# Decoder layer: scores right behind the values' product, the residual a step later, and the first cross scores inside self attention

**Profile.** How to read it: one execution, slowest core, us unless ns; L and a number is a source line. 1 busy time by engine, 2 the same in 40 slices (tenths; PEclk the granted TensorE clock), 3 DMA queues, 4 the chain that set the end, 5 groups by cost and what they waited for, 6 DMA issues and landing times.

```text
span 753.0 us, 17627 instructions
## 1 busy us (share of the span) xinstructions
PE 679.8 (90%) x4632; PEld 460.6 (61%) x4633; DVE 505.9 (67%) x1647; ACT 286.2 (38%) x597; POOL 389.7 (52%) x510
## 2 busy tenths in 40 slices
PE   5899986788999999887999999999999999999764
PEld 3666664365657667554666766666666666666421
DVE  5688785599888888646566666666666666666426
ACT  2666762355565674630222222222222222222103
POOL 5144433126777766773466655665566555555220
PEclk9999997798899999999999999999999999999888
DMA  8633330125462622233598888888888899987874
GB/s 237 188 121 119 120 119 1 32 90 185 150 208 77 215 79 99 83 118 117 135 218 195 204 207 218 197 219 205 204 220 201 213 196 207 197 205 129 244 202 162
DMA packets 96715, 123.02 MB, mean 163 GB/s; under 512 B 11040, under 2 KB 76800, under 8 KB 96512
## 3 DMA queue, kind: packets, MB, share of 16 engines
q1 hardware_dynamic: 38608, 56.76, 22.5%
q0 software_dynamic: 23616, 30.69, 22.0%
q10 hardware_dynamic: 34416, 34.66, 17.0%
HBM read 71.33 MB, written 50.73 MB: 162 GB/s over the span
## 4 chain that ended last, share of the span: by engine, by line
PE 73%; DVE 11%; issue 5%; DMA 4%; ACT 3%; SPq 2%; DVEq 1%; POOL 0%; POOLq 0%; ACTq 0%
PE ps L969 20%; PE ps L988 14%; PE ps L979 6%; PE ps L845 4%; PE ps L814 4%; PE ps L959 4%; PE ps L834 3%; PE ps L854 3%; PE ps L823 3%; PE ps L698 3%; PE ps L786 2%; PE ps L729 2%; DMA reg_v<-acc_d 2%; DMA acc_d<-reg_q,toks 1%; PE ps L746 1%
## 5 line engine op out<-in xcount | busy, mean ns | idle before, releaser
L504 POOL DMA_INDIRECT acc_d<-reg_q,toks x132 | 207.8, 1574 | 165.9 <-DVE reg_q L1323 146.5
L969 PE MATMUL ps<-wring,reg_q 128*128 x528 | 179.5, 463 | 1.7 <-DVE reg_q L1293 1.7
L988 PE MATMUL ps<-wring,reg_q 88*128 x528 | 136.8, 381 | 0.6 <-ACT reg_q L663 0.6
L988 PEld LDWEIGHTS ps<-wring,reg_q 88*128 88x128 f32 x528 | 99.9, 190 | 37.0 <-issue 5.1
L483 POOL DMA_INDIRECT rows_d<-x_sb,slot x96 | 93.6, 975 | 38.2 <-issue 27.3
L969 PEld LDWEIGHTS ps<-wring,reg_q 128*128 128x128 f32 x528 | 90.8, 192 | 30.1 <-issue 2.4
L663 ACT ACTIVATE reg_q<-ps 88x256 f32<-88x256 f32 x132 | 50.2, 380 | 135.1 <-PE ps L979 115.1
L667 ACT ACTIVATE reg_q<-ps 128x176 f32<-128x176 f32 x132 | 41.9, 318 | 139.6 <-PE ps L969 139.6
L1293 DVE COPY reg_q<-ps 128x256 f32<-128x256 f32 x132 | 56.1, 425 | 49.8 <-PE ps L959 44.1
L1323 DVE TENSOR_SCALAR reg_q<-ps,wcol 128x256 f32<-128x256 f32 x132 | 63.9, 484 | 32.5 <-PE ps L988 32.2
L1303 DVE TENSOR_TENSOR reg_q<-reg_q,ps 128x176 f32<-128x176 f32 x132 | 44.7, 338 | 48.8 <-ACT reg_q L667 48.3
(11 more groups left out here) (201 smaller groups left out, 1039.4 us busy)
## 6 DMA issues: line engine op xcount, KB each, us to landing
wring<-in_wgu SPq DMA_DIRECT2D x64, 352.0 KB
reg_q<-rows_d ACTq DMA_DIRECT2D x134, 136.0 KB, 3.2
wring<-in_wdn SPq DMA_DIRECT2D x64, 176.0 KB
rows_d<-pad ACTq DMA_DIRECT2D x4, 2176.0 KB, 8.9
acc_d<-pad ACTq DMA_DIRECT2D x4, 1664.0 KB, 8.9
reg_qk<-in_ctxT SPq DMA_DIRECT2D x256, 8.0 KB
reg_qk<-acc_d SPq DMA_DIRECT2D x8, 512.0 KB, 8.6
acc_d<-reg_q,toks POOLq DMA_INDIRECT x132, 4.7
```

What stands on the lines that cost most here:

```text
L504: g.indirect_dma_start(out=acc_d[:, :], out_offset=bass.IndirectOffsetOnAxis(ap=toks[:, q:q + 1], axis=0), in_=y_sb[:, q, :], in_offset=No ...
L969: last = mm(ps[:, 2 + r, 0:2 * F], xgT[:, r, c * P:(c + 1) * P], wring[:, bass.ds(w_slot * W_SLOT + c * 2 * F, 2 * F)], start=(c == 0), st ...
L988: last = mm(ps[:, 6 + r, 0:D], actT[0:FH, r, c * P:(c + 1) * P], wring[0:FH, bass.ds(slots[0] * W_SLOT + WGU + c * D, D)], start=(c == 0), ...
```

**Timings so far.**

| what | before |
|---|---|
| time, median of 3 runs | 757.01 us (756.37 to 758.55) |
| the profiled execution: its time, its span | 754.79 us, 753.0 us |
| busy over the span: PE, DVE, ACT, POOL | 90%, 67%, 38%, 52% |
| values' products (L757): second tile, third from last, last | start at 34.17, 113.50, 125.46 us |
| one values' product (L757), one tile's scores (L746) on TensorE | 1.13, 1.09 us |
| bias (L1078), query block (L1085, every second step), mask (L1105) on VectorE | 1.21, 1.28, 1.23 us |
| residual (L1115), its two statistics (L1117, L1119) on VectorE | 0.42, 0.43, 0.18 us |

**Reference program.**

```python
x = layernorm(x + self_attention(x))           # 32 x 64 tokens, D = 256, 16 heads of 16; alibi, tanh cap at 30, causal softmax
x = layernorm(x + cross_attention(x, ctx, ctx))  # 32 query heads of 8 on 8 key/value heads, 64 context rows of 64
x = layernorm(x + moe(x))                      # 64 experts (256 -> 2 x 176 -> 256), 6 per token, and a shared one of 352
```

**Change tried.** TensorE's step i now makes the scores of tile i + 2 right behind the values' product; keys, queries and values are made a step earlier (the loop starts at -5). VectorE does the residual and the statistics of tile i - 1 at the start of step i, then the context of tile i, then the bias of tile i + 2. In the last steps of self attention, TensorE turns the rows of tiles 0 and 1 into banks 2 and 3 and makes the cross scores of tile 0 there; VectorE and ScalarE do that tile's softmax. Cross attention starts at step 0.

```diff
             # ScalarE
             def self_step(i, r):
...
+                if i == NT - 3:
+                    for j in range(2):
+                        sc.wait_ge(x1_t, j + 1)
+                        a.activation(x1T[:, j, :, :].rearrange("p c t -> p (c t)"), ps[:, 2 + j, 0:D], ACT.Copy).then_inc(x1_ev, 1)
+                if i >= NT - 1:
+                    cross_exp(0, 0, i - (NT - 1))
+                if there(i, 5) and i % 2:
+                    keys_in((i + 5) // 2)
                 if there(i, 4) and i % 2 == 0:
-                    keys_in((i + 4) // 2)
-                if there(i, 3) and i % 2:
-                    queries_in((i + 3) // 2)
-                if there(i, 3):
-                    v_in(i + 3)
+                    queries_in((i + 4) // 2)
+                if there(i, 4):
+                    v_in(i + 4)
...
-            for i in range(-4, NT + 1):
+            for i in range(-5, NT + 1):
                 self_step(i, i % 2)
...
-            tiles(sc, cross_step, 2, 2)
+            tiles(sc, cross_step, 0, 2)
             # TensorE
             def self_step(i, r):
...
                     last.then_inc(pv_mm, 1)
+                if there(i, 2):
+                    scores_of(i + 2)
+                if i == NT - 3:
+                    pe.wait_ge(x1_done, 2)
+                    pe.wait_ge(qk_ev, EV * NT // 2)
+                    pe.wait_ge(qk_dve, NT // 2)
+                    pe.wait_ge(v_ev, 2 * NT)
+                    for j in range(2):
+                        for c in range(KC):
+                            last = pe.transpose(ps[:, 2 + j, c * P:(c + 1) * P], x_sb[:, j, c * P:(c + 1) * P], ident[:])
+                        last.then_inc(x1_t, 1)
+                if i == NT - 2:
+                    pe.wait_ge(x1_ev, 2)
+                    scores(0, 0, 0)
+                if i == NT - 1:
+                    scores(0, 0, 1)
+                if there(i, 5) and i % 2:
+                    keys_of((i + 5) // 2)
                 if there(i, 4) and i % 2 == 0:
-                    keys_of((i + 4) // 2)
-                if there(i, 3) and i % 2:
-                    queries_of((i + 3) // 2)
+                    queries_of((i + 4) // 2)
...
-                if there(i, 3):
-                    values_of(i + 3)
+                if there(i, 4):
+                    values_of(i + 4)
...
                     last.then_inc(o_mm, 1)
-                if there(i, 2):
-                    scores_of(i + 2)
-
-            for i in range(-4, NT):
+
+            for i in range(-5, NT):
                 self_step(i, i % 2)
+            pe.wait_ge(biased, NT)
+            scores(1, 1, 0)
             pe.wait_ge(ctx_n, NT)
-            pe.wait_ge(biased, NT)
...
-            tiles(pe, cross_step, 2, 2)
+            tiles(pe, cross_step, 0, 2)
             # VectorE
             def self_step(i, r):
-                if there(i, 1):
-                    j, q = i + 1, 1 - r
+                if there(i, -1):
+                    j = i - 1
+                    ve.wait_ge(o_mm, j + 1)
+                    ve.wait_ge(relc, 2 + j // GROUP)
+                    v.tensor_tensor(res[:, 0, :], ps[:, 7, 0:D], x_sb[:, j, 0:D], ALU.add).then_inc(o_res, 1)
...
+                    v.bn_aggr(lmv[:], lstats[:]).then_inc(ln_stat, 1)
+                if there(i):
+                    ve.wait_ge(pv_mm, i + 1)
...
+                if there(i, 2):
+                    j, q = i + 2, r
                     ve.wait_ge(sc_mm, j + 1)
                     wait(ve, pv_mm, j - 1)
                     v.tensor_tensor(prob[:, q, :].rearrange("p (c g n) -> p g c n", c=KC, g=2),
...
-                if there(i, 2) and i % 2 == 0:
-                    p = (i + 2) // 2
+                if there(i, 3) and i % 2:
+                    p = (i + 3) // 2
...
-                if there(i):
-                    ve.wait_ge(o_mm, i + 1)
...
-                    v.bn_aggr(lmv[:], lstats[:]).then_inc(ln_stat, 1)
+                if NT - 2 <= i < NT:
+                    softmax_in(0, 0, i - (NT - 2))
...
-            tiles(ve, cross_step, 2, 2)
+            tiles(ve, cross_step, 0, 2)
```

More of the change, by code:

```diff
@@ L128, in decoder @@
         xT_ps, rk_ps, lg_ps = ps[:, 7, 0:D], ps[:, 7, 0:2 * NE], ps[:, 7, 0:NE]
-        def x1T_ps(i):
-            return ps[:, 6 + i, 0:D] if isinstance(i, int) and i < 0 else xT_ps
         x_sb = sb("x_sb", [P, NT, ROW])
@@ L550, in pad_rows, with cross_exp @@
                 sc.dma_start(pad_at[:, e, :], pad[:].unsqueeze(1).to_broadcast([P, NE // 4, ROW])).then_inc(pads, 16)
+            def cross_exp(i, r, c):
+                sc.wait_ge(xs_sub, i * KC + c + 1)
+                a.activation(xprob[:, r, c, :], xprob[:, r, c, :], ACT.Exp, scale=XD ** -0.5).then_inc(xs_exp, 1)
             def self_step(i, r):
@@ L580, in _ @@
                     pad_rows(i // 3)
-            def cross_exp(i, r, c):
-                sc.wait_ge(xs_sub, i * KC + c + 1)
-                a.activation(xprob[:, r, c, :], xprob[:, r, c, :], ACT.Exp, scale=XD ** -0.5).then_inc(xs_exp, 1)
             def cross_evict(i, c):
@@ L617, in cross_step @@
                     wait(sc, xs_mm, (j - 1) * KC)
-                    a.activation(x1T[:, r, :, :].rearrange("p c t -> p (c t)"), x1T_ps(i), ACT.Copy).then_inc(x1_ev, 1)
+                    a.activation(x1T[:, r, :, :].rearrange("p c t -> p (c t)"), xT_ps, ACT.Copy).then_inc(x1_ev, 1)
                 if there(i):
@@ L748, in scores_of, with scores @@
                 last.then_inc(sc_mm, 1)
+            def scores(i, r, c):
+                if c == 0:
+                    pe.wait_ge(xk_in[r], ((i - r) // 2 + 1) * 256 if isinstance(i, int) else (i - r) * 128 + 256)
+                    pe.wait_ge(x1_ev, i + 1)
+                wait(pe, xs_sub, (i - 1) * KC + c + 1 if i else c)
+                if c == 1:
+                    n, f = shared_at(i - 1)
+                    if 0 <= f < 3:
+                        pe.wait_ge(sh_in, n * 3 + f + 1)
+                    elif f == 3:
+                        pe.wait_ge(sd_ev, n * 2 + 2)
+                for g in range(2):
+                    half = slice(g * RT, (g + 1) * RT)
+                    for b in range(2):
+                        t = slice(b * S, (b + 1) * S)
+                        last = mm(ps[t, (2 * c if i else 2) + g, :], x1T[half, r, c, t], xkeys[r][half, c, :, t],
+                                  start=True, stop=True)
+                last.then_inc(xs_mm, 1)
             def self_step(i, r):
@@ L906, in cross_step @@
                     for c in range(KC):
-                        last = pe.transpose(x1T_ps(i)[:, c * P:(c + 1) * P], x_sb[:, j, c * P:(c + 1) * P], ident[:])
+                        last = pe.transpose(xT_ps[:, c * P:(c + 1) * P], x_sb[:, j, c * P:(c + 1) * P], ident[:])
                     last.then_inc(x1_t, 1)
@@ L1071, in with_bias, with softmax_in @@
                 v.tensor_tensor(rows, rows, bo_sb[:].unsqueeze(1).to_broadcast([P, GROUP, D]), ALU.add).then_inc(relc, 1)
-            def self_step(i, r):
-                if there(i, 1):
-                    j, q = i + 1, 1 - r
+            def softmax_in(i, r, c):
+                ve.wait_ge(xs_mm, i * KC + c + 1)
+                if not (isinstance(i, int) and i < 2):
+                    ve.wait_ge(xp_t, (i - 2) * KC + c + 1)
+                wait(ve, xs_sub, i * KC + (c - 1))
+                bank = 2 * c if i else 2
+                s = ps[:, bank:bank + 2, :].rearrange("p a (h t) -> p (a h) t", t=S)
+                v.tensor_reduce(xmax[:, c, :], s, AX, ALU.max).then_inc(xs_max, 1)
+                ve.wait_ge(xs_max, i * KC + c + 1)
+                v.tensor_tensor(xprob[:, r, c, :].rearrange("p (h t) -> p h t", t=S), s,
+                                xmax[:, c, :].unsqueeze(2).to_broadcast([P, HC, S]), ALU.subtract).then_inc(xs_sub, 1)
+            def self_step(i, r):
+                if there(i, -1):
[3 more added lines that the diff above has]
+                    v.tensor_tensor(res[:, 0, :], ps[:, 7, 0:D], x_sb[:, j, 0:D], ALU.add).then_inc(o_res, 1)
+                    ve.wait_ge(o_res, j + 1)
+                    v.bn_stats(lstats[:], res[:, 0, :]).then_inc(ln_part, 1)
+                    ve.wait_ge(ln_part, j + 1)
+                    v.bn_aggr(lmv[:], lstats[:]).then_inc(ln_stat, 1)
+                if there(i):
+                    ve.wait_ge(pv_mm, i + 1)
+                    wait(ve, ctx_t, i - 1)
+                    cp = ps[:, 4 + r, 0:8 * 34].rearrange("p (j b e) -> p j b e", j=8, b=2)
+                    v.reciprocal(crec[:, r, :, :], cp[:, :, :, HD:HD + 1].rearrange("p j b e -> p j (b e)")).then_inc(ctx_rec, 1)
+                    ve.wait_ge(ctx_rec, i + 1)
+                    v.tensor_tensor(ctxn[:, r, :].rearrange("p (b j e) -> p j b e", b=2, j=8), cp[:, :, :, 0:HD],
+                                    crec[:, r, :, :].unsqueeze(3).to_broadcast([P, 8, 2, HD]), ALU.mult).then_inc(ctx_n, 1)
+                if there(i, 2):
+                    j, q = i + 2, r
```

**Forecast.** TensorE was taken as nearly the bound in self attention, busy 18.35 of 20 us. The terms 4 - 1 + 7 = 10 us took 757.0 to 747.0 us, between 741.0 and 753.0, with chance 0.85 of faster.

**After the run.** The kernel now needs 0.84% more time.

The changed kernel took 763.13 us (median of 6 runs, 758.52 to 770.61) against 755.54 us of the kernel before in the same set of runs: ratio 1.0084, 95% interval [1.0049, 1.0119]. The ratio leaves out the run of 770.61 us, which ran slower than the others at a lower clock. The change makes the kernel 0.8% slower, where 747.0 us was forecast. The profiled execution took 761.05 us with a span of 759.3 us, 6.3 us more than the span of before.

What follows compares the result with a forecast made beforehand.

Steps and rivals of the forecast that it cites:

- the body: Self attention's steps: scores fill TensorE's gap before the context transpose, bias comes a step early; 4 us won of 6.6 at most.
- the start: Filling of the self attention loop: the extra step at the start costs 1 us.
- the seam: Self to cross attention: two cross steps fall away, tile 0's softmax goes into the last self steps; 7 us won.
- the softmax now stands ahead of residuals: VectorE's order at the passage into cross attention: given, with the last normalization's wait, for counting 7 us and not 10.
- The way to slower that I named: Thinner last self steps keep the clock at 1.2 GHz through the first two or three cross steps; about 762 us, slower 0.06.

**Why the prediction was wrong.**

The forecast was a sum: 4 us won in the body of self attention, 1 us lost at the start, 7 us won at the seam, where self attention passes into cross attention. The two profiled executions differ by +7.22 us up to the second values' product, -3.65 us from there to the last one, +0.77 us from there to the end of cross attention and +1.96 us in the experts, 6.3 us in all. So the loss itself arises at the start, and the gain that was to outweigh it is missing at the seam; of the 16 us between forecast and trace the seam is the largest part, 7.8 us, and the start the next, 6.2 us.

The main cause, then: in the last steps of self attention VectorE waits for GpSimd's reciprocal root with the cross softmax behind it in its order, 7.84 us in three waits, and TensorE is left idle for 3.25 and 3.55 us, so the seam wins nothing. With only the three normalizations moved behind the softmax, the changed kernel went from 763.13 us (ratio to before 1.0084 [1.0049, 1.0119]) to 748.70 us (0.9911 [0.9871, 0.9951]). From the last values' product to tile 1's cross output it took 33.44 us before and 34.45 us in the changed kernel; with the last of the three normalizations moved it took 28.21 us, with all three 22.30 us. The second cause is the late start: with the output bias made a step earlier the kernel took 754.73 us (0.9974 [0.9933, 1.0014]).

- **The body, forecast at 4 us: near in size, right in part in its mechanism.** From the second to the last values' product it took 87.64 us instead of 91.29, 3.65 us less. Scores in the gap behind the values' product and a bias a step early were to spare TensorE idle time; its idle time between these marks fell from 11.86 to 9.25 us, 2.61 us. The other 1.04 us is busy time: with everything made a step earlier, one tile's values (1.03 us) and one set of queries (1.99 us) are made ahead of the second product and no longer behind it, while turns and scores of cross attention (0.66 and 1.09 us) have come in. So part of this gain is paid for at the start.
- **The start, forecast at 1 us of loss: mis-sized.** It was 4.26 us at the first values' product and 7.22 us at the second. I counted the added step but not VectorE's order in it: tile 0's mask stands behind the query block, the output bias and the rows' bias, though its exp had been done 4 us earlier, and TensorE idled 2.91 us for it. Not all of the 7.22 us is the order's: in the profiled execution half clock followed the idling (1.93 us for a product of 1.13) and the second product came 9.10 us behind the first, but with the cross scores and softmax put back into cross attention's own steps, the same start and the same idling were followed by full clock, and the second product came 5.95 us behind the first. Over the changed kernel and the three made from it that keep this start, the first product lay 4.3 to 5.9 us behind that of before. Made a step earlier, the output bias let the second product start at 34.27 us, as before (35.93 us in the kernel that had the last normalization moved too).
- **The seam, forecast at 7 us of gain: the step that failed.** I counted one wait for the last normalization (3.07 us in the trace before) and took the first turn on TensorE as the mark. That mark did come sooner: 11.09 us behind the last values' product instead of 16.56. But what follows it hangs on tile 1's softmax on VectorE, and this started 15.89 us behind that product instead of 16.68, a gain of 0.8 us. The sentence "the softmax now stands ahead of residuals" saw half of it: the residual a step later puts the start and the end of a normalization into the same step. In the body the bias, the query block and the mask fill GpSimd's time, all but waits of at most 1.03 us; in the last steps bias and query block are gone, and VectorE waits 2.29, 2.47 and 3.08 us. Two such waits, 4.7 us, stood in the kernel before too. The softmax that was moved forward fills none of them: each half stands behind one wait and ahead of the residual that starts the next. With the normalizations behind the softmax it fills them, and 1.7 us of waits are left from 116 to 146 us.
- **That the new order and the seam's new work clash is shown.** The seam's work on the old order took 750.82 us (0.9886 [0.9808, 0.9964]); VectorE waited 0.7 us for GpSimd there from 116 to 146 us, against 9.5 us with both. The new order without it took 757.89 us (1.0035 [0.9996, 1.0075]), with 9.4 us of such waits. If the two did not touch each other, the ratios would multiply to 0.992, and their upper ends to 1.0039; both together measured 1.0084 [1.0049, 1.0119]. Whether the order alone loses less than both together is not shown: those two intervals overlap.
- **The way to slower that I named, about 762 us by a low clock in the first cross steps, came with a chance of 0.06, and about its time was measured; that is luck.** Matmuls did run at half clock from 148.9 to about 162 us, and tile 0's to tile 1's output took 10.75 us instead of 8.20. But the kernel before ran at half clock too, from 123.5 to about 146 us: over 120 to 160 us the granted clock was 0.74 before and 0.77 in the changed kernel, so the low clock moved and added nothing to the loss there. With the three waits gone, the same thin steps had 0.96 over that stretch, so thin steps as such do not force it. That idling brings it down was not tried by itself, and at the start the same 2.91 us was followed by half clock in one kernel and by full clock in another. The Trainium skill, "TensorE: Matmul & The Clock Gate", in the section on the clock gate, says that the throttled state is the default and that activity releases it; the rows at the seam agree: from 140 to 160 us the granted clock was 0.67 with the idling and 0.91 without the three waits.

What stays open: the gains do not add. Moving the last normalization alone took the kernel to 754.14 us (ratio 1.0001), the earlier output bias alone to 754.73 us (0.9974), and both to 751.36 us (0.9997 [0.9955, 1.0038]), not the 745 to 748 that two separate losses would give. Up to tile 1's cross output the trace of the kernel with both is 12.4 us ahead of the changed kernel; then it shows low clock, 0.67 and 0.73, from 160 to 200 us, but why the clock fell there was not tried. Of the 6.3 us between the two profiled spans, 2.0 us arise within the experts' part, which the change leaves as it was; this too was not traced to a cause, and executions of one kernel differ by more than that (the kernel before took 751.83 to 758.55 us).

**What to carry to other kernels.**

When an engine's order is rotated, look at each pair of instructions with another engine's work between them, and count what still stands between the two in the first and in the last steps, where the pipeline is thin: what is hidden in the body is a bare wait there. Take as the mark of a seam not the first instruction that comes sooner, but the one on which the next ones hang. A gain in the body of a short loop (here 3.65 us over 14 steps) is soon lost by a fill that is a few instructions longer; and where work was only moved ahead of the loop, its part of that gain is no gain.

**What the runs showed of the hardware.**

GpSimd's small operations became longer under VectorE's mask. In the changed kernel the timeline shows:

```profile
126.92 1.22 DVE L1142 TENSOR_TENSOR prob<-prob,mask 128x1024 f32<-128x1024 f32 x1
127.05 1.30 POOL L108 TENSOR_SCALAR ltmp<-lrs,ltmp 128x1 f32<-128x1 f32 x1
```

This 128x1 operation took 0.34 us where no such instruction of VectorE ran beside it, and here it ended at 128.35, just behind the mask's end at 128.14. Under the bias, which has one input in PSUM, it took 0.34 us (at 121.59, beside the bias from 121.47 to 122.68). Between 20 and 146 us its longest was 1.30 us in the changed kernel, and 0.34 us both before and with the seam on the old order, where the mask does not fall into the normalization. There another 128x1 operation of the same chain was lengthened in the same way by the rows' bias, a sum of two SBUF inputs: it took 1.07 us instead of 0.19 at 40.59 us in the kernel before. So the new order lengthens the wait that it also lays bare: from GpSimd's first operation to VectorE's normalization 3.95 us for tile 13 (126.48 to 130.43), against 2.99 us for tile 15 (141.48 to 144.47), which has no mask beside it. The Trainium skill, "GPSIMD Engine Reference", in its specifications, says that GpSimd's SBUF interfaces are shared with VectorE and contended by VectorE instructions with two SBUF inputs; the mask is one, and the trace agrees. It goes the other way too: VectorE's normalization (L1146) took 1.29 to 1.41 us instead of 0.41 the four times that a GpSimd copy of 64x1024 started beside it (at 53.78, 66.42, 79.66 and 92.43 us), and never more than 0.41 us in the kernel before.
